# A depthwise 7x7 of 128x128 images: 128x128 bands in fp32r parts, or eight TensorE tiles of 38x32 in fp32

## The chip, the cores and the metric

The kernel runs on one core of a Trainium2 chip. The metric is the device time of one execution in microseconds; the runs before the change took 7332.98, 7333.6 and 7336.73 us, median 7333.6. A profile is one further execution, recorded by the hardware profiler.

## What is computed

A network of four layers on x of shape (4, 64, 128, 128): an encoder and decoder of five levels (128x128 down to 8x8), a gated convolution layer, and two wavelet layers, all in fp32. Each level of the encoder is one block, and the change touches the first line of the first block:

```python
def _block(x, l, K, p):
    C = x.shape[1]
    h = x + _conv(x, p['blk_cpe_w'][l], p['blk_cpe_b'][l], 3, groups=C)
    h = _bn(_pw(h, p['blk_fc1_w'][l], p['blk_fc1_b'][l]), p['blk_fc1_g'][l], p['blk_fc1_be'][l])
    ...
```

That is: for each of 64 channels, a 7x7 filter of its own over four images with a padding of 3, plus x itself (the residual). Its bias is folded into the next step's shift.

## The kernel before

The network is a row of stages, each written as one function with a program for each engine. A stage opens with a barrier of all engines, its engines talk through semaphores, and SyncE waits at its end until the last store has landed; the next stage opens behind that. So stages don't overlap. Between stages, tensors lie in HBM: `hx[l]` is the input of level l with a border of 3 zeros (134x134 at level 0), `cpe[l]` the result of the depthwise step. The stage ahead of the change is the 3x3 convolution `conv3x3` ("conv0"), the one behind it `pointwise_threshold` ("fc0_").

`cpe_bands` (lines 380 to 496) computes level 0. It works one channel at a time, with the 128 image rows on the partitions and 4 images x 128 columns = 512 in the free dimension. The sum over the 7 row offsets is a product with a banded 128x128 matrix; the 7 column offsets dw are 7 such matrices, applied to x shifted by dw columns, and they add up in one PSUM bank. The bands are made on the host (`bands`, array `band0`) and loaded.

To multiply in fp32 at the rate of fp32r, both operands are cut in two: ScalarE copies x and band to fp32r (`x_high`, `band_high`, lines 451 and 452), GpSimd subtracts that from the original (`split_low`, line 68), and TensorE sums high x high, high x low and low x high: 3 x 7 = 21 matmuls of 128x128x512 a channel (line 481). VectorE adds the centre of x to the bank and writes `out` (line 495). SyncE issues all transfers: 4 channels make a turn, with 4 loads of x (lines 418), one of the bands (line 420) and 4 stores (line 427); two turns' buffers alternate:

```python
with sp.Fori(0, turns // 2 - 1) as it:
    for e in range(2):
        store(e, it * 2 + e)
        load(e, it * 2 + (e + 2))
```

The stage is opened by `stage`, which lets GpSimd raise each semaphore by START = 1 ahead of the barrier; other stages use `counted`, whose semaphores start at 0 and whose engine programs are unrolled.

Three other pieces of the program are read below. `conv3x3` runs fp32 matmuls on four 64x64 tiles of TensorE (two halves of the partitions by two halves of the output partitions), 24 a call of `products` (line 285). The aggregation of level 0 has `pe_dist` (line 1332), four fp32 matmuls whose outputs are four groups of 32 PSUM partitions. `cpe_tiles` (line 562) is the depthwise step of levels 1 and 2: two 64x64 tiles or four 32x32 tiles on the diagonal, with loads from SyncE and ScalarE.

Of the kernel before, what the change touches and what calls it, by code (L numbers as in the profile page):

```python
# [12 lines left out]
P = 128  # L13
C = 64
# [365 lines left out]
def cpe_bands(nc, name, src, bands, dst, size):  # L380

    H = W = size
    G = P // H
    N = IMG // G  # L390
    CH, turns = 4, C // 4
    in_parts = N * W == BANK

    s_v = src.rearrange("p (m c) h w -> h c (p m) w", m=2)
    d_v = dst.rearrange("p (m c) h w -> h c (p m) w", m=2)
    images = [divmod(m, G) for m in range(IMG)]
    with ExitStack() as ctx:
        sb = lambda nm, shape, dtype=F32: ctx.enter_context(nc.sbuf_tensor(name + nm, shape, dtype))
        x = [sb(f"x{e}", [P, CH, N, W + 6]) for e in range(2)]
        band = [sb(f"band{e}", [P, CH, 7, P]) for e in range(2)]  # L400
        x_high, x_low = ([sb(f"{nm}{k}", [P, N, W + 6], F32R) for k in range(CH if in_parts else 0)] for nm in ("x_high", "x_low"))
        band_high, band_low = ([sb(f"{nm}{k}", [P, 7, P], F32R) for k in range(CH if in_parts else 0)]
                               for nm in ("band_high", "band_low"))
        out = [sb(f"out{e}", [P, CH, N, W]) for e in range(2)]
        acc = [ctx.enter_context(nc.psum_tensor(f"{name}ps{k}", [P, BANK], F32)) for k in range(CH)]
        v = ctx.enter_context(stage(nc, *[f"{nm}_{k}" for nm in ("cut", "split", "summed", "added") for k in range(CH)],
                                    *pair_names("loaded", "stored"), "bands_zeroed"))
        block = v[0]
        cut, split, summed, added = (v[1 + CH * q:1 + CH * (q + 1)] for q in range(4))
        loaded, stored = v[1 + 4 * CH:3 + 4 * CH], v[3 + 4 * CH:5 + 4 * CH]  # L410
        zeroed = v[-1]


        @block.sync
        def _(sp):
            def load(e, turn):
                for m, (q, g) in enumerate(images):
                    sp.dma_start(x[e][g * H:(g + 1) * H, :, q, :], s_v[3:H + 3, bass.ds(turn * CH, CH), m, :]).then_inc(loaded[e], 16)
                for g in range(G):
                    sp.dma_start(band[e][g * H:(g + 1) * H, :, :, g * H:(g + 1) * H], bands[:, bass.ds(turn * CH, CH), :, :])\  # L420
                      .then_inc(loaded[e], 16)

            def store(e, turn):
                for k in range(CH):
                    sp.wait_ge(added[k], START + turn + 1)
                for m, (q, g) in enumerate(images):
                    sp.dma_start(d_v[:, bass.ds(turn * CH, CH), m, :], out[e][g * H:(g + 1) * H, :, q, :]).then_inc(stored[e], 16)

            if G > 1:
                sp.wait_ge(zeroed, START + 2)  # L430
            for e in range(2):
                load(e, e)
            with sp.Fori(0, turns // 2 - 1) as it:
                for e in range(2):
                    store(e, it * 2 + e)
                    load(e, it * 2 + (e + 2))
            for e in range(2):
                store(e, turns - 2 + e)
            for e in range(2):
                sp.wait_ge(stored[e], START + 16 * IMG * (turns // 2))  # L440

        @block.scalar
        def _(act):
            if not in_parts:
                return
            with act.Fori(0, turns // 2) as it:
                for e in range(2):
                    act.wait_ge(loaded[e], START + (it + 1) * (16 * (IMG + G)))
                    for k in range(CH):
                        act.wait_ge(summed[k], START + it * 2 + e)  # L450
                        act.activation(x_high[k][:], x[e][:, k], ACT.Copy).then_inc(cut[k], 1)
                        act.activation(band_high[k][:], band[e][:, k], ACT.Copy).then_inc(cut[k], 1)

        @block.gpsimd
        def _(pool):
            if not in_parts:
                return
            with pool.Fori(0, turns // 2) as it:
                for e in range(2):
                    for k in range(CH):  # L460
                        pool.wait_ge(cut[k], START + it * 4 + (2 * e + 2))
                        split_low(pool, x_low[k][:], x[e][:, k], x_high[k][:]).then_inc(split[k], 1)
                        split_low(pool, band_low[k][:], band[e][:, k], band_high[k][:]).then_inc(split[k], 1)

        @block.tensor
        def _(pe):
            with pe.Fori(0, turns // 2) as it:
                for e in range(2):
                    if not in_parts:
                        pe.wait_ge(loaded[e], START + (it + 1) * (16 * (IMG + G)))  # L470
# [15 lines left out]
        def _(dve):  # L486
            if G > 1:
                for e in range(2):
                    dve.memset(band[e][:], 0.0).then_inc(zeroed, 1)
# [1948 lines left out]
```

## Time and profile before

| | us |
|---|---|
| median of the runs | 7333.6 |
| the profiled execution's own time | 7338.77 |
| its span (first to last instruction) | 7336.9 |
| TensorE busy | 5212.0 (71%) |
| VectorE busy | 5287.3 (72%) |
| ScalarE busy | 4292.9 (59%) |
| GpSimd busy | 3933.6 (54%) |

The busy time is an average over some forty stages with different limits. A stage is read by its window: which engine is busy all through it, and who waits for whom. In the page's slices, each digit is the busy share of a fortieth of the span in tenths. The stage of level 0's depthwise step lies in the second to fourth slice, from 212.6 to 561 us.

### The profile page before, as it was taken

To read this page: it belongs to the slowest core of one execution; us is meant where nothing else is said; L and a number is where in the kernel's file an instruction comes from. 1 tells how busy PE (TensorE), PEld (TensorE's weight loads), DVE (VectorE), ACT (ScalarE), POOL (GpSimd) and SP (SyncE) were. 2 spreads that over 40 slices of the span, in tenths; PEclk is the share of its full clock that TensorE was granted. 3 is DMA by queue.
4 is the path that set the end of the run, shared out by engine and by line. 5 is a ranking of instruction groups with operands and counts; after the bars stand their busy time and mean duration, and the time that the engine had idled before them with its cause. 6 is when DMAs were issued, how large, how long until landed. Compare 5 with 4: busy or idle time off the path is not lost. (4 is left out here: it accounts for less than half of the span.)

```text
span 7336.9 us, 87989 instructions
## 1 busy us (share of the span) xinstructions
PE 5212.0 (71%) x29814; PEld 1849.8 (25%) x30006; DVE 5287.3 (72%) x5867; ACT 4292.9 (59%) x4546; POOL 3933.6 (54%) x1456
## 2 busy tenths in 40 slices
PE   8896776677777677698777774324498757778897
PEld 2672111111111111132311131111132212254462
DVE  7114999999999899765399946434556467687696
ACT  2225999899999899776299932111111312345657
POOL 6563999899999899500299804013475235400000
PEclk9998999999999999999899987557799978899898
DMA  6557111101131101277400052213556869944445
GB/s 192 180 179 230 24 24 34 70 35 24 24 46 24 46 35 46 61 198 181 130 1 12 1 142 40 53 52 115 217 171 172 252 202 255 258 118 144 164 126 195
DMA packets 892914, 820.38 MB, mean 112 GB/s; under 512 B 448274, under 2 KB 778792, under 8 KB 866168
## 3 DMA queue, kind: packets, MB, share of 16 engines
q1 hardware_dynamic: 850168, 802.34, 38.5%
q10 hardware_dynamic: 42368, 13.17, 0.8%
q8 instruction: 217, 3.56, 0.2%
q14 instruction: 161, 1.32, 0.1%
HBM read 510.70 MB, written 304.65 MB: 111 GB/s over the span
## 5 line engine op out<-in xcount | busy, mean ns | idle before, releaser
L1275 POOL TENSOR_TENSOR ag_D<-ag_X 128x2048 f32<-128x2048 f32 (+15 forms) x920 | 2818.5, 3098 | 837.7 <-DMA ag_X<-h 725.2
L1339 PE MATMUL ag_slot<-ag_S,ag_w 128*128 128x512 bf16 x4770 | 1457.1, 385 | 870.8 <-DVE ag_J L1379 783.2
L1379 DVE TENSOR_TENSOR ag_J<-ag_J,ag_slot 128x1024 f32<-128x1024 f32 x1220 | 1431.1, 1214 | 84.6 <-DMA ag_J<-xj 47.1
L1389 DVE SCALAR_TENSOR_TENSOR ag_J<-ag_slot,ag_J 128x1024 f32<-128x1024 f32 (+11 forms) x1660 | 1459.5, 931 | 0.0
L1306 ACT ACTIVATE ag_slot<-ag_D 128x1024 f32<-128x1024 f32 x1240 | 1271.0, 1025 | 163.3 <-DVE ag_J L1389 92.8
L1290 ACT ACTIVATE ag_A<-ag_D 128x2048 f32<-128x2048 f32 x620 | 1174.1, 1894 | 0.0
L1339 PEld LDWEIGHTS ag_slot<-ag_S,ag_w 128*128 128x128 bf16 x4960 | 282.0, 97 | 2263.5 <-DVE ag_J L1379 1366.1
L1332 PE MATMUL ag_dist<-ag_A,ag_given 128*32 128x512 f32 x4960 | 662.4, 606 | 23.6
L274 POOL TENSOR_TENSOR dc_v<-dc_slab 128x1152 f32<-128x1152 f32 (+3 forms) x144 | 316.6, 2233 | 399.1 <-DMA dc_slab<-skip 303.1
L1298 ACT ACTIVATE ag_S<-ag_dist,ag_limit 128x512 bf16<-128x512 f32 x620 | 471.4, 760 | 1.0 <-PE ag_dist L1332 1.0
L274 POOL TENSOR_TENSOR c_v<-c_slab 128x1152 f32<-128x1152 f32 x96 | 256.0, 2694 | 379.4 <-DMA c_slab<-r 215.8
L285 PE MATMUL dc_mids<-dc_v,dc_w_sum 64*64 64x512 f32 (+2 forms) x2304 | 231.5, 558 | 270.9 <-DVE dc_w_sum L364 270.9
L285 PE MATMUL c_mids<-c_v,c_w_sum 64*64 64x512 f32 x1536 | 203.4, 682 | 172.2 <-DVE c_w_sum L364 111.2
L1587 ACT ACTIVATE gr_g<-gr_f,shift,scale 128x512 f32<-128x512 f32 (+2 forms) x352 | 240.5, 763 | 114.5 <-PE gr_f L1553 114.5
L495 DVE TENSOR_TENSOR cpe_out<-cpe_ps,cpe_x 128x512 f32<-128x512 f32 x64 | 44.2, 691 | 308.8 <-PE cpe_ps L481 308.8
L822 ACT ACTIVATE fc_h<-fc_acc,shift,scale 128x1024 f32<-128x1024 f32 (+2 forms) x46 | 52.5, 1142 | 362.0 <-PE fc_acc L803 362.0
L2014 DVE RECIPROCAL wa_gg<-wa_gg 67x268 f32<-67x268 f32 x128 | 233.5, 1824 | 4.4
L285 PE MATMUL dc_ends<-dc_v,dc_w 64*64 64x512 f32 (+2 forms) x2304 | 224.2, 542 | 1.3 <-issue 1.3
L958 POOL MEMSET agr_J<- 128x1536 f32 (+2 forms) x6 | 3.8, 658 | 402.3 <-POOLq L50 402.3
L481 PE MATMUL cpe_ps<-cpe_x_high,cpe_band_high 128*128 128x512 f32 x448 | 180.3, 402 | 32.0 <-POOL cpe_band_low L68 31.7
L309 ACT ACTIVATE dc_out<-dc_out,shift,scale 128x2048 f32<-128x2048 f32 (+2 forms) x24 | 45.7, 1903 | 250.5 <-DVE dc_out L344 250.5
L803 PE MATMUL fc_acc<-fc_x,fc_w 128*128 128x512 f32 (+2 forms) x184 | 89.7, 622 | 137.1 <-DMA fc_x<-cpe 137.1
(226 smaller groups left out, 8230.0 us busy)
## 6 DMA issues: line engine op xcount, KB each, us to landing
ag_X<-h SPq DMA_DIRECT2D x18, 2048.0 KB, 12.2
xj<-ag_J SPq DMA_DIRECT2D x18, 2048.0 KB, 7.4
c_mul<-gated SPq DMA_DIRECT2D x128, 256.0 KB, 9.1
wa_x<-r SPq DMA_DIRECT2D x128, 256.0 KB, 2.9
u<-wa_x SPq DMA_DIRECT2D x128, 256.0 KB, 2.4
mn_x<-u SPq DMA_DIRECT2D x64, 512.0 KB, 5.3
cpe_band<-in_band SPq DMA_DIRECT2D x16, 1792.0 KB, 8.4
gr_hj<-h SPq DMA_DIRECT2D x168, 128.0 KB, 2.9
```

The source lines that it names most:

```text
L274: pool.tensor_tensor(diff[k % VS][s][j][:], a, b, op).then_inc(v_made, 1)
L285: mm = nc.tensor.matmul(acc[half(f), m, q, 0:N], weight(j, s, dh, m), rows, start=(s == dh == 0), stop=(s == ns - 1 and dh == 2))
L1275: pool.tensor_tensor(self.tile_part(self.d[u % self.DEPTH][:], u, piece), self.span(g, axis, there, there + hi - lo), self.span(g, axis, l ...
L1290: act.activation(self.a[u % 3][:], self.d[u % self.DEPTH][:], ACT.Abs).then_inc(self.absed, 1)
L1298: act.activation(self.s[u % 3][:], self.dist[u % 2][:], ACT.Sign, bias=self.limit[:, 1 + p:2 + p], scale=self.limit[:, 0:1])\
L1306: act.activation(self.slot[v % self.SLOTS][:].rearrange("c b s -> c (b s)"), self.d[u % self.DEPTH][:, h * self.SUB:(h + 1) * self.SUB], A ...
L1332: mm = self.nc.tensor.matmul(self.dist[u % 2][32 * k:32 * k + 32, :], self.given[:, 8, 0:32], self.a[u % 3][:, k * BANK:(k + 1) * BANK], s ...
L1339: mm = self.nc.tensor.matmul(self.slot[v % self.SLOTS][:, b, :], self.w[:, weights + 2 * h + b, :], self.s[u % 3][:], start=False, stop=Tr ...
L1379: dve.tensor_tensor(best, best, new, ALU.max).then_inc(self.dve_steps, 1)
L1389: dve.scalar_tensor_tensor(out=best, in0=self.slot_part(v, lo, hi), scalar=-1.0, in1=best, op0=ALU.mult, op1=ALU.max)\
L1587: act.activation(g2[b % 2][:, k, :], f_ps[k][:, 0:T], ACT.Gelu, bias=sh(key), scale=sc(key)).then_inc(f_gelu, 1)
L2014: dve.reciprocal(gg[k][:], gg[k][:]).then_inc(gate_made, 1)
```

## The change

`cpe_quarters` takes the place of `cpe_bands` for level 0. The image is cut into NBLK = 4 blocks of RB = 32 output rows. A block needs K = 38 input rows, and its banded matrix for one dw is 38x32, the same for all four blocks. Two channels are worked at once, in a step k of 32: channel k on the partitions 0 to 37 (g = 0) and channel 32 + k on 64 to 101 (g = 1). So a step is 7 x 4 x 2 = 56 fp32 matmuls with 38 rows, 32 output partitions and 512 columns; block b writes the PSUM partitions 32b to 32b + 31 of bank g. There is no splitting into parts, so ScalarE computes nothing. Four pairs of PSUM banks are a ring.

The residual is added to the taps: GpSimd adds a 38x32 shifted identity (`eye`) to the tap matrix of dw = 3, once for each channel, as soon as its quarter of the taps is there; VectorE then only copies the two banks of a step to `out`.

For each channel and step x is loaded in five transfers: 48 rows for each of the first three blocks (10 more than the matmul reads) and 32 and 6 rows for the last. SyncE issues those of g = 0, ScalarE those of g = 1, into a ring of XR = 6. The taps come in four quarters of 8 steps, each as two transfers of 38 rows of 7168 B (one for each g), all issued by SyncE, between the loads of x of the first steps. SyncE also issues the stores, two a step, 128 rows each. The load of step k waits until step k - 6 is summed; the matmuls of step k wait for both channels' x, the quarter of the taps with its identity, and the copies of step k - 4.

In SyncE's program, at the stage's opening, the first turns of `cpe_bands` stand so (`cpe0_x0` and `cpe0_x1` are the two turns' buffers):

```order
L1061 UNCONDITIONAL_BRANCH
L414 UNCONDITIONAL_BRANCH
L418 DMA cpe0_x0<-hx0 128x4x134 x4
L420 DMA cpe0_band0<-in_band0 128x3584
L418 DMA cpe0_x1<-hx0 128x4x134 x4
L420 DMA cpe0_band1<-in_band0 128x3584
```

After the change (`cpe0_x0` to `cpe0_x5` are the ring, one step's g = 0 channel each; `in_band0` now holds the taps):

```order
L428 DMA cpe0_eye<-in_eye 38x32 x2
L415 DMA cpe0_w<-in_band0 38x1792 x2
L408 DMA cpe0_x0<-hx0 48x4x134 x3
L408 DMA cpe0_x0<-hx0 32x4x134
L408 DMA cpe0_x0<-hx0 6x4x134
L408 DMA cpe0_x1<-hx0 48x4x134 x3
L408 DMA cpe0_x1<-hx0 32x4x134
L408 DMA cpe0_x1<-hx0 6x4x134
L415 DMA cpe0_w<-in_band0 38x1792 x2
L408 DMA cpe0_x2<-hx0 48x4x134 x3
L408 DMA cpe0_x2<-hx0 32x4x134
L408 DMA cpe0_x2<-hx0 6x4x134
```

The same pattern, x of a step and then a quarter of the taps, goes on for steps 3 and 4, so that all four quarters of the taps stand ahead of the x of step 4.

In ScalarE's program, at the stage's opening, `cpe_bands` has its conversions, a pair for each channel behind the wait for the turn's loads:

```order
L450 ISA
L451 ACTIVATE cpe0_x_high0<-cpe0_x0 128x536
L452 ACTIVATE cpe0_band_high0<-cpe0_band0 128x896
L451 ACTIVATE cpe0_x_high1<-cpe0_x0 128x536
L452 ACTIVATE cpe0_band_high1<-cpe0_band0 128x896
```

After the change ScalarE issues the g = 1 channel's x of one step after the other:

```order
L464 UNCONDITIONAL_BRANCH
L408 DMA cpe0_x0<-hx0 48x4x134 x3
L408 DMA cpe0_x0<-hx0 32x4x134
L408 DMA cpe0_x0<-hx0 6x4x134
L408 DMA cpe0_x1<-hx0 48x4x134 x3
L408 DMA cpe0_x1<-hx0 32x4x134
L408 DMA cpe0_x1<-hx0 6x4x134
```

No taps stand between them, and six steps' x are issued before the first wait. In TensorE's program 21 matmuls to a bank become 56 to a pair of banks; the two halves of the partitions alternate from one matmul to the next, and a tile's next matmul comes eight places later.

The diff, with the removed lines of `cpe_bands` left out:

```diff
-def cpe_bands(nc, name, src, bands, dst, size):
...
+def cpe_quarters(nc, name, src, taps, eye, dst):
+    H = W = SIZE[0]
+    NBLK, RB = 4, 32
+    K = RB + 6
+    KS = C // 2
+    XR, OR, RING, WQ = 6, 4, 4, 4
+    KW = KS // WQ
     s_v = src.rearrange("p (m c) h w -> h c (p m) w", m=2)
     d_v = dst.rearrange("p (m c) h w -> h c (p m) w", m=2)
+    rows = lambda g: slice(g * C, g * C + K)
+    parts = [(b, 0, 48) for b in range(NBLK - 1)] + [(NBLK - 1, 0, 32), (NBLK - 1, 32, K - 32)]
     with ExitStack() as ctx:
+        sb = lambda nm, shape: ctx.enter_context(nc.sbuf_tensor(name + nm, shape, F32))
+        w = sb("w", [P, KS, 7, RB])
+        one = sb("eye", [P, RB])
+        x = [sb(f"x{k}", [P, NBLK, IMG, W + 6]) for k in range(XR)]
+        out = [[sb(f"out{k}{g}", [P, IMG, W]) for g in range(2)] for k in range(OR)]
+        acc = [[ctx.enter_context(nc.psum_tensor(f"{name}ps{k}{g}", [P, BANK], F32)) for g in range(2)] for k in range(RING)]
+        block, *v = ctx.enter_context(counted(nc, "centred", "summed", "copied_0", "copied_1", "eye_loaded",
+                                              *[f"w_loaded_{q}" for q in range(WQ)], *[f"x_loaded_{k}" for k in range(XR)],
+                                              *[f"stored_{k}" for k in range(OR)]))
+        centred, summed, copied, eye_loaded = v[0], v[1], v[2:4], v[4]
+        w_loaded, x_loaded, stored = v[5:5 + WQ], v[5 + WQ:5 + WQ + XR], v[5 + WQ + XR:]
+        there = lambda k: 0 <= k < KS
+        def load_rows(queue, k, g):
+            for b, first, count in parts:
+                queue.dma_start(x[k % XR][g * C + first:g * C + first + count, b],
+                                s_v[b * RB + first:b * RB + first + count, g * KS + k, :, :]).then_inc(x_loaded[k % XR], 16)
         @block.sync
         def _(sp):
+            def load_w(q):
+                for g in range(2):
+                    sp.dma_start(w[rows(g), q * KW:(q + 1) * KW], taps[:, g * KS + q * KW:g * KS + (q + 1) * KW, :, :])\
+                      .then_inc(w_loaded[q], 16)
+            def load(k):
+                reach(sp, summed, k - XR + 1)
+                load_rows(sp, k, 0)
+            def store(k):
+                for g in range(2):
+                    sp.wait_ge(copied[g], k + 1)
+                    sp.dma_start(d_v[:, g * KS + k, :, :], out[k % OR][g][:]).then_inc(stored[k % OR], 16)
+            for g in range(2):
+                sp.dma_start(one[rows(g), :], eye).then_inc(eye_loaded, 16)
+            load_w(0)
+            for k in range(KS + XR - 1):
+                if there(k):
+                    load(k)
+                if 1 <= k < WQ:
+                    load_w(k)
+                if there(k - XR + 1):
+                    store(k - XR + 1)
+            for k in range(OR):
+                sp.wait_ge(stored[k], 32 * (KS // OR))
+        @block.gpsimd
+        def _(pool):
+            pool.wait_ge(eye_loaded, 32)
+            for k in range(KS):
+                if k % KW == 0:
+                    pool.wait_ge(w_loaded[k // KW], 32)
+                for g in range(2):
+                    pool.tensor_tensor(w[rows(g), k, 3, :], w[rows(g), k, 3, :], one[rows(g), :], ALU.add).then_inc(centred, 1)
+        @block.tensor
+        def _(pe):
+            for k in range(KS):
+                pe.wait_ge(centred, 2 * k + 2)
+                pe.wait_ge(x_loaded[k % XR], 16 * 2 * len(parts) * (k // XR + 1))
+                for g in range(2):
+                    reach(pe, copied[g], k - RING + 1)
+                for dw in range(7):
+                    for b in range(NBLK):
+                        for g in range(2):
+                            a = acc[k % RING][g][b * RB:(b + 1) * RB, :].rearrange("h (m w) -> h m w", w=W)
+                            mm = nc.tensor.matmul(a, w[rows(g), k, dw, :], x[k % XR][rows(g), b, :, dw:dw + W],
+                                                  start=(dw == 0), stop=(dw == 6))
+                mm.then_inc(summed, 1)
         @block.scalar
         def _(act):
+            for k in range(KS):
+                reach(act, summed, k - XR + 1)
+                load_rows(act, k, 1)
         @block.vector
         def _(dve):
+            for k in range(KS):
+                dve.wait_ge(summed, k + 1)
+                reach(dve, stored[k % OR], 32 * (k // OR))
+                for g in range(2):
+                    dve.tensor_copy(out[k % OR][g][:].rearrange("h m w -> h (m w)"), acc[k % RING][g][:]).then_inc(copied[g], 1)
...
@@ -2233,7 +2213,7 @@
         conv3x3(nc, "conv0", [a.x], a.conv0_w, hx[0], 3, S0, ACT.Identity, 1.0, raw("conv0_b"))
         for l in range(LEVELS):
             if l < 1:
-                cpe_bands(nc, f"cpe{l}_", hx[l], a.band[l], cpe[l], SIZE[l])
+                cpe_quarters(nc, f"cpe{l}_", hx[l], a.band[0], a.eye, cpe[l])
             elif l < 3:
                 cpe_tiles(nc, f"cpe{l}_", hx[l], a.band[l], cpe[l], SIZE[l])
             else:
@@ -2318,6 +2298,15 @@
             h = g + dh - 3
             if 0 <= h < size:
                 out[h, :, :, g] = w[:, 0, dh, :]
+    return out
+def taps_of_rows(w, rows):
+    out = np.zeros((rows + 6, C, 7, rows), np.float32)
+    for o in range(rows):
+        for dh in range(7):
+            out[o + dh, :, :, o] = w[:, 0, dh, :]
     return out
@@ -2340,7 +2329,11 @@
         arrays[f"dec_w{i}"] = conv_taps(L("dec_w")[i])
     arrays["conv1_w"] = conv_taps(M("conv1_w"))
     arrays["conv2_w"] = conv_taps(M("conv2_w"))
-    for l in range(3):
+    arrays["band0"] = taps_of_rows(L("blk_cpe_w")[0], 32)
+    eye = np.zeros((38, 32), np.float32)
+    eye[3:35] = np.eye(32)
+    arrays["eye"] = eye
+    for l in range(1, 3):
         arrays[f"band{l}"] = bands(L("blk_cpe_w")[l], SIZE[l])
     for l in range(3, LEVELS):
         arrays[f"cpe_w{l}"] = both(L("blk_cpe_w")[l].reshape(C, 49))
@@ -2423,6 +2416,7 @@
         aps[name] = nc.dram_tensor(f"in_{name}", v.shape, mybir.dt.from_np(v.dtype), kind="ExternalInput").ap()
     a.x, a.conv0_w, a.d0_w, a.conv1_w, a.conv2_w = aps["x"], aps["conv0_w"], aps["d0_w"], aps["conv1_w"], aps["conv2_w"]
     a.dec_w = [aps[f"dec_w{i}"] for i in range(4)]
+    a.eye = aps["eye"]
     a.band = [aps[f"band{l}"] for l in range(3)]
     a.cpe_w = [None] * 3 + [aps[f"cpe_w{l}"] for l in range(3, LEVELS)]
     a.cpe_b, a.fc1_w, a.tab, a.raw = aps["cpe_b"], aps["fc1_w"], aps["tab"], aps["raw"]
```

## Rows read from the trace of the kernel before

**Rows 1.** The page's slices, 183 us each: busy tenths, granted clock

```profile
PE   8896776677777677698777774324498757778897
...
PEclk9998999999999999999899987557799978899898
DMA  6557111101131101277400052213556869944445
```

**Rows 2.** A window in the stage's middle, with its columns

```profile
core 0: us, PE busy (x) PEld busy (x) DVE busy (x) ACT busy (x) POOL busy (x), PEclk, DMA share, GB/s
300.00:400.00 100.00, 99.58 (x420) 78.58 (x419) 13.83 (x20) 28.76 (x40) 67.28 (x40) 1.00 0.60 196
```

**Rows 3.** Groups by line, 212 to 560 us

```profile
L481 PE MATMUL cpe_ps<-cpe_x_high,cpe_band_high 128*128 128x512 f32 x448 | 180.3, 402 | 32.0 <-POOL cpe_band_low L68 31.7
...
L495 DVE TENSOR_TENSOR cpe_out<-cpe_ps,cpe_x 128x512 f32<-128x512 f32 x64 | 44.2, 691 | 308.8 <-PE cpe_ps L481 308.8
```

**Rows 4.** Timeline of the stage's start and end: start us, us, engine, line

```profile
212.64 2.04 SPq L418 DMA_DIRECT2D cpe_x<-hx  x4
...
228.76 0.79 PE L481 MATMUL cpe_ps<-cpe_x_high,cpe_band_high 128*128 128x512 f32 x1 [29.47 <-POOL cpe_band_low L68]
...
553.65 0.40 PE L481 MATMUL cpe_ps<-cpe_x_high,cpe_band_low 128*128 128x512 f32 x1
...
554.87 2.38 SPq L427 DMA_DIRECT2D cpe<-cpe_out  x4
561.00 0.36 SPq L784 DMA_DIRECT2D fc_w<-in_fc_w  x1
```

**Rows 5.** Timeline of TensorE in conv0, four 64x64 tiles

```profile
70.37 5.32 PE L285 MATMUL conv0ends<-conv0v,conv0w 64*64 64x512 f32 x48
...
75.52 5.32 PE L285 MATMUL conv0mids<-conv0v,conv0w_sum 64*64 64x512 f32 x48
```

**Rows 6.** Timeline of TensorE, level 0's aggregation, four 128x32 tiles

```profile
1002.52 1.07 PE L1332 MATMUL ag_dist<-ag_A,ag_given 128*32 128x512 f32 x8
```

**Rows 7.** Timeline of TensorE, level 2's depthwise, four 32x32 tiles

```profile
4354.18 24.56 PE L562 MATMUL cpe_ps<-cpe_x,cpe_band 32*32 32x128 f32 x770 [14.90 <-DMA cpe_x<-hx]
```

**Rows 8.** DMA traffic, 545 to 561 us: four stores of 128 rows

```profile
DMA packets 2113, 1.06 MB, mean 66 GB/s; under 512 B 64, under 2 KB 2112, under 8 KB 2112
q1 hardware_dynamic: 2112, 1.05, 22.1%
```

**Rows 9.** DMA traffic, 262.5 to 266 us: bands alone

```profile
DMA packets 98, 1.18 MB, mean 336 GB/s; under 512 B 16, under 2 KB 16, under 8 KB 16
q1 hardware_dynamic: 98, 1.18, 79.2%
```

**Rows 10.** DMA traffic, 3482 to 3520 us: level 1's depthwise, two queues

```profile
DMA packets 13244, 7.53 MB, mean 198 GB/s; under 512 B 12958, under 2 KB 12958, under 8 KB 12958
q1 hardware_dynamic: 6596, 5.73, 79.4%
q10 hardware_dynamic: 6645, 1.76, 31.9%
```

**Rows 11.** DMA traffic of one store of 36 rows, and its window

```profile
DMA packets 48, 0.24 MB, mean 70 GB/s; under 512 B 12, under 2 KB 12, under 8 KB 48
taps<-mt_out ACTq DMA_DIRECT2D x1, 237.7 KB
...
5880.00:5880.50 0.50, 0.00 (x0) 0.00 (x0) 0.00 (x0) 0.00 (x0) 0.00 (x0) 1.00 0.77 189
```

**Rows 12.** Windows after TensorE's first matmul of the stage

```profile
229.00:233.00 4.00, 4.00 (x10) 3.13 (x11) 0.00 (x0) 0.33 (x1) 4.00 (x3) 0.50 0.29 122
233.00:252.00 19.00, 19.00 (x78) 15.06 (x78) 2.44 (x4) 4.85 (x7) 15.87 (x10) 0.95 0.00 1
```

**Rows 13.** What SyncE waited for at the stage's opening and at the next

```profile
SPq L50 <- PEq L50: 2.1, 1, 2.1
...
SPq L1060 <- PEq L1060: 0.5, 1, 0.5
```

More of the change, by code:

```diff
@@ L377, in _ @@
                     join(k)
-def cpe_bands(nc, name, src, bands, dst, size):
[L388 to L392, printed above, removed]
+def cpe_quarters(nc, name, src, taps, eye, dst):
[5 more added lines that the diff above has]
+    KW = KS // WQ
     s_v = src.rearrange("p (m c) h w -> h c (p m) w", m=2)
     d_v = dst.rearrange("p (m c) h w -> h c (p m) w", m=2)
-    images = [divmod(m, G) for m in range(IMG)]
+    rows = lambda g: slice(g * C, g * C + K)
+    parts = [(b, 0, 48) for b in range(NBLK - 1)] + [(NBLK - 1, 0, 32), (NBLK - 1, 32, K - 32)]
@@ L397, in cpe_bands @@
     with ExitStack() as ctx:
[L398 to L410, printed above, removed]
@@ L415, in _ @@
         def _(sp):
[L416 to L440, printed above, removed]
+            def load_w(q):
+                for g in range(2):
+                    sp.dma_start(w[rows(g), q * KW:(q + 1) * KW], taps[:, g * KS + q * KW:g * KS + (q + 1) * KW, :, :])\
+                      .then_inc(w_loaded[q], 16)
@@ L442, in _ @@
         @block.scalar
         def _(act):
[L444 to L470, printed above, removed]
-                    for k in range(CH):
-                        if in_parts:
-                            pe.wait_ge(split[k], START + it * 4 + (2 * e + 2))
-                            products = ((band_high[k], x_high[k]), (band_high[k], x_low[k]), (band_low[k], x_high[k]))
-                        else:
-                            products = ((band[e][:, k], x[e][:, k]),)
-                        pe.wait_ge(added[k], START + it * 2 + e)
-                        a = acc[k][:, 0:N * W].rearrange("h (m w) -> h m w", w=W)
-                        for dw in range(7):
-                            for q, (b, rows) in enumerate(products):
-                                mm = nc.tensor.matmul(a, b[:, dw, :], rows[:, :, dw:dw + W], start=(dw == q == 0),
-                                                      stop=(dw == 6 and q == len(products) - 1))
-                        mm.then_inc(summed[k], 1)
+            for k in range(KS):
+                reach(act, summed, k - XR + 1)
+                load_rows(act, k, 1)
@@ L485, in _ @@
         @block.vector
         def _(dve):
-            if G > 1:
-                for e in range(2):
-                    dve.memset(band[e][:], 0.0).then_inc(zeroed, 1)
-            with dve.Fori(0, turns // 2) as it:
-                for e in range(2):
-                    dve.wait_ge(stored[e], START + it * (16 * IMG))
-                    for k in range(CH):
-                        dve.wait_ge(summed[k], START + it * 2 + (e + 1))
-                        dve.tensor_tensor(out[e][:, k], acc[k][:, 0:N * W].rearrange("h (m w) -> h m w", w=W),
-                                          x[e][:, k, :, 3:W + 3], ALU.add).then_inc(added[k], 1)
+            for k in range(KS):
[3 more added lines that the diff above has]
+                    dve.tensor_copy(out[k % OR][g][:].rearrange("h m w -> h (m w)"), acc[k % RING][g][:]).then_inc(copied[g], 1)
```

1 line of the change is left out of this document (removed).

## The prediction

> **What bounds the kernel now.** I read the page's slices first. TensorE is busy 8 or 9 tenths in the first three slices of 183 us, while the 16 DMA engines stand at 5 to 7 tenths and the granted clock is at 9 [rows 1]. Stage by stage, the depthwise 7x7 of level 0 has TensorE busy for the whole of its middle, at the full clock of 2.4 GHz, with the DMA engines at 0.60 [rows 2]. The groups say who waits: VectorE idles 308.8 us for TensorE's sums, TensorE only 32 us for its operands, nearly all of it the start [rows 3]. So the stage ends with TensorE, and nothing outside it overlaps it: its first load is issued at 212.64, its matmuls run from 228.76 to 554.05, its stores follow, and the next stage's first load is issued at 561.00 [rows 4]. The first load to the last matmul is 341.4 us, and that stretch alone is changed. It is 4.7% of the span, and no more than that can be won.
>
> **TensorE's work.** It loses 64 channels x 21 = 1344 fp32r matmuls of 128x128 (325.3 us) and gets 32 steps of 56 fp32 matmuls of 38x32. An fp32 matmul shows as two records in this trace: conv0's 24 per call show as 48. So each of the eight tiles has 14 records a step. What is a round of eight records worth? The nearest row is conv0's, with four 64x64 tiles side by side: 48 records in 75.52 - 70.37 = 5.15 us, 12 rounds of **0.429 us** [rows 5], which is the time of one record's 512 columns; four tiles thus cost what one does. Four column tiles on the same rows, each streaming other data, also overlap: 8 records in 1.07 us, two rounds of about 0.43 and a tail [rows 6]. The new tiles are these two patterns crossed. A round of eight needs a record and its weight load each 54 ns; level 2's 32x32 tiles issue 770 in 24.56 us, 32 ns each [rows 7]. So I take 0.429: a step is 14 x 0.429 = **6.0 us**. The ends: never less, as a tile's own records follow each other; at the upper end eight tiles go four at a time, 12.0 us.
>
> **The transfers.** What is moved changes more than the matmuls. Removed are 29.4 MB of 128x128 bands; they become 2.2 MB of taps. The rows of x are read with their halo: 48+48+48+32+6 = 182 rows instead of 128, so 182 x 4 x 64 = 46,592 packets of 536 B instead of 32,768; the stores stay 32,768 of 512 B. Prices of a packet: four stores alone take 2048 packets in 22.1% of 16 us x 16 engines, 27.6 ns each [rows 8]; a 14,336 B packet of the bands takes about 0.54 us (82 of them are 79.2% of 3.5 x 16) [rows 9], so 0.27 us for a taps row of 7168 B. With two queues at work, as the new stage has, level 1 shows 12,958 small packets and 286 large ones in 38 us (608 us of 16 engines, whose shares by queue add up to over 100%, so none was idle): (608 - 154)/12,958 = 35 ns each [rows 10]. I take **36 ns**, nearest to that; ends 27.6 and 45. A step's 2 channels are then, on the engines with most, 96 packets in and 64 out (the 6-row pieces fall on some engines only): 160 x 0.036 = 5.8 us, just under TensorE's 6.0. SyncE's 7 issues a step, at 0.5 to 0.6 us each [rows 4], take 4 us: covered, with ScalarE issuing the other half and no longer doing activations.
>
> **The taps.** They are what I expect to be late. A transfer of 36 rows shows 48 packets, 12 of them small, and 0.77 of the engines busy, where four stores of 128 rows show 64 small ones, 16 each [rows 8, 11]: one small packet per engine used, so 36 rows went over 12 engines, the largest divisor up to 16. By that pattern 38 rows go over **two**. The trace has no 38-row transfer; the ends are 16 engines (5 us in all) and one (82 us). On two, each of the 8 transfers puts 19 rows x 0.27 = 5.1 us on the same two engines, 41 us in all. The Trainium skill, "DMA: Bandwidth & Descriptors", in its section on why a DMA increments its semaphore by 16, gives the same choice of engines as a rule, under which 38 gives 2; the row of 36 agrees with it. If instead all transfers were spread alike, the result would be the first rival's.
>
> SyncE issues taps 0, x 0, x 1, taps 1, x 2, taps 2, x 3, taps 3, x 4 in that order. So on those engines, ahead of step 4, stand the taps (41.0 us), SyncE's x of steps 0 to 4 (240 packets, 8.6) and, taking turns with them, ScalarE's x of steps 0 to 8 (432 packets, 15.6): 65.2, with about 1.8 for the first packet's start and the report of the last: step 4 begins 67 us after the first issue. Step 0 begins at about 18 (10.3 of taps 0, 4.8 for 48 packets of SyncE's x and 86 of ScalarE's that take turns with both, 1.0 for issuing the identity, 1.8), against 16.1 now [rows 4]. Without the wait step 4 would begin at 42, so some 25 us are lost at steps 2, 3 and 4. From there TensorE has the slower pace: 28 x 6.0 = 168.2.
>
> **Small terms.** TensorE's first matmuls after idling run at a granted clock of 0.50, the 1.2 GHz level, till about 233, and over the next 19 us it is 0.95 [rows 12], as if another 1.9 us of them were at half: 6.1 us at half pace, 3.0 lost. The new stage pays that after the last wait (earlier ones lie in the waits): +3.0. The stage is opened with `counted`, without the GpSimd increments of `stage`: SyncE waited 2.1 us there and 0.5 at a `counted` one [rows 13]: -1.6. At the end a second PSUM copy (+0.7, as VectorE's add [rows 3]) stands against two store issues less and half the bytes: -1.0 in all. GpSimd's 64 additions of the identity to the middle tap are 38x32 each, follow the taps of their quarter at once, and are steps ahead of TensorE from then on: nothing.
>
> **Sum.** New: 67 + 168.2 + 3.0 - 1.6 = 236.6 against 341.4, so -104.8; with the end -105.8. The profiled execution took 7338.8 us (span 7336.9), which gives 7233; it lies 5.2 above the median of the runs, 7333.6, and from that I predict **7228**.
>
> **Rivals.** (1) The taps are no hindrance (spread over all engines, or drained much faster by two). Step 0 begins at about 8, no wait follows: 8 + 192.2 + 3.0 - 1.6 = 202, time 7193. Against it: the row of 36. (2) A round of eight costs more than a round of four. The mechanism: eight tiles' starts and ends no longer hide in each other, and each round costs what one of a short burst does, 1.07/2 = 0.535 us [rows 6]. Step 7.5; 67 + 28 x 7.5 + 3.0 - 1.6 = 278, time 7270. For it: no row has eight tiles; against it: conv0's rounds show no such loss. The Trainium skill, "TensorE: Matmul & The Clock Gate", in its part on packing small matmuls, gives a measured 10.6 times for 16 tiles, that is a loss of a third; applied to 8 tiles (an estimate) it would make a step 9.1 us and the time about 7314. (3) The DMA engines become the bound: packets of 536 B on two queues cost 45 ns. Then 160 x 0.045 x 32 = 230, plus the taps' 41, less the last stores (9), plus start and last step (8): 270, less the 1.6 of the opening, time 7260. For it: 36 ns is within 4% of the limit (37.5). Against: single-queue prices of 28. (4) **Slower**: the tiles do not run eight at a time, since two row tiles of four column tiles each want eight streams at once, but four. Steps of 12.0 hide the taps: 18 + 32 x 12.0 + 1.4 = 404, +62, time 7395. It decides from 10.1 us a step, 0.72 a round. Against it: both halves of the pattern overlap in the rows.
>
> **How the numbers follow.** Forecast (7210 to 7245) 0.58; rival 1 0.12; rival 2 0.09; rival 3 0.10; rival 4 0.05; the rest (0.06) lies between 7245 and 7330. The range 7188 to 7274 takes in rivals 1 to 3 and leaves out 0.11, and with the unsharp edges some 0.15 to 0.2. A measurement here tells 0.2%, 15 us, from no change: faster 0.94, same 0.01, slower 0.05.
>
> **What would show it.** Steps of 6.0 us between VectorE's pairs of copies after the fourth; waits of TensorE for taps or x before steps 2, 3 and 4 and none of note later; the weight loads in groups of eight each 0.43 us; taps landing 10 us apart while the DMA share is low; packets with few small ones for the taps. I am wrong if the stage is evenly slower than 6 us a step (rival 2, or 3 if TensorE waits for x), if step 4 begins before 45, or if records of eight tiles come in two batches of four.

## The result, and the profile after the change

The changed kernel takes **7413.97 us** (median of 4, 7399.01 to 7421.03) beside 7333.29 us for the kernel before: ratio 1.0106, 95% interval 1.0092 to 1.0121. It is slower by 1.1% where 1.4% less was predicted. The profiled execution took 7419.36 us, its span is 7417.5.

The page of the changed kernel, slices and groups, against [rows 1, 3]:

```profile
PE   8798677677777677699677774224398747778897
...
PEclk9557999999999999999899986557699979889898
...
L460 PE MATMUL cpe_ps<-cpe_x,cpe_w 38*32 38x512 f32 x3584 | 383.0, 1057 | 37.5 <-POOL cpe_w L447 37.5
...
L476 DVE COPY cpe_out<-cpe_ps 128x512 f32<-128x512 f32 x64 | 41.2, 686 | 378.3 <-PE cpe_ps L460 378.3
```

Read the PEclk row first. The second to fourth slices hold the stage; they stood at 9, 9 and 8 and now read 5, 5 and 7. TensorE is as busy in them as before, and VectorE waits for it as before: the stage still ends with TensorE, at half the clock. Windows of the stage (the columns are those of [rows 2]):

```profile
206.00:233.00 27.00, 0.00 (x0) 0.00 (x0) 0.00 (x0) 0.00 (x0) 2.43 (x10) 0.50 0.61 145
...
240.00:260.00 20.00, 20.00 (x200) 5.97 (x192) 2.58 (x4) 0.00 (x0) 3.94 (x16) 0.50 0.36 91
...
300.00:400.00 100.00, 100.00 (x944) 29.60 (x936) 10.31 (x16) 0.00 (x0) 0.00 (x0) 0.50 0.51 121
```

All eight windows from 206 to 620 us read 0.50. TensorE is busy 100.00 of 100 us, the DMA engines 0.51, and no window reaches the 2.4 GHz level that the stage before the change had in its middle [rows 2]. Next, the timelines of weight loads, of VectorE, of TensorE, of SyncE and of GpSimd:

```profile
400.18 0.25 PEld L460 LDWEIGHTS cpe_ps<-cpe_x,cpe_w 38*32 38x32 f32 x8 [0.60 <-issue]
401.04 0.25 PEld L460 LDWEIGHTS cpe_ps<-cpe_x,cpe_w 38*32 38x32 f32 x8 [0.60 <-issue]
...
257.69 1.29 DVE L476 COPY cpe_out<-cpe_ps 128x512 f32<-128x512 f32 x2 [10.66 <-PE cpe_ps L460]
269.64 1.29 DVE L476 COPY cpe_out<-cpe_ps 128x512 f32<-128x512 f32 x2 [10.66 <-PE cpe_ps L460]
...
233.45 48.24 PE L460 MATMUL cpe_ps<-cpe_x,cpe_w 38*32 38x512 f32 x448 [34.22 <-POOL cpe_w L447]
285.01 334.76 PE L460 MATMUL cpe_ps<-cpe_x,cpe_w 38*32 38x512 f32 x3136 [3.32 <-POOL cpe_w L447]
...
624.79 0.35 SPq L764 DMA_DIRECT2D fc_w<-in_fc_w  x1
...
229.90 5.07 POOL L447 TENSOR_TENSOR cpe_w<-cpe_w,cpe_eye 38x32 f32<-38x32 f32 x16 [43.67 <-DMA cpe_w<-in_band]
```

The weight loads come in groups of eight, one group each 0.853 us. Twice 0.43 is 0.86, so this is what a round of eight records costs at half the clock. The eight loads stand together and not in two groups of four; experiment 1 settles that by its step. A step is 11.95 us between VectorE's pairs of copies, 14 rounds. The matmuls end at 619.77, and the next stage's first load is issued at 624.79 against 561.00 [rows 4]: **+63.8 us** in the stage. The other 16.8 us of the spans' difference come after it. There no work was changed; experiment 7 asks whether they belong to the change.

One trap is in these rows: the wait of 3.32 us before 285.01, step 4's, is put down to GpSimd. But step 4's taps lie in the first quarter, and GpSimd was through with that quarter by 235. What was still missing at 285 was step 4's x, which stands in SyncE's queue behind all the taps.

### The profile page after: what moved, and what is told of

Same layout as the page of the kernel before. It is cut to its first block and busy times, and to the rows that moved or that the text cites. A ratio compares the mean times of both kernels' runs of the same rounds, so it can differ in the third digit from the quotient of the medians.

```text
span 7417.5 us, 92264 instructions
## 1 busy us (share of the span) xinstructions
PE 5320.8 (72%) x32246; PEld 1712.7 (23%) x32246; DVE 5282.7 (71%) x5867; ACT 4200.3 (57%) x4418; POOL 3730.6 (50%) x1392
## 5 line engine op out<-in xcount | busy, mean ns | idle before, releaser
L1319 PE MATMUL ag_slot<-ag_S,ag_w 128*128 128x512 bf16 x4960 | 1499.6, 385 | 832.1 <-DVE ag_J L1359 765.0
L274 POOL TENSOR_TENSOR c_v<-c_slab 128x1152 f32<-128x1152 f32 x96 | 236.9, 2497 | 401.9 <-DMA c_slab<-r 198.2
L460 PE MATMUL cpe_ps<-cpe_x,cpe_w 38*32 38x512 f32 x3584 | 383.0, 1057 | 37.5 <-POOL cpe_w L447 37.5
L476 DVE COPY cpe_out<-cpe_ps 128x512 f32<-128x512 f32 x64 | 41.2, 686 | 378.3 <-PE cpe_ps L460 378.3
```

Of the source, the lines that this page charges most:

```text
L274: pool.tensor_tensor(diff[k % VS][s][j][:], a, b, op).then_inc(v_made, 1)
L460: mm = nc.tensor.matmul(a, w[rows(g), k, dw, :], x[k % XR][rows(g), b, :, dw:dw + W], start=(dw == 0), stop=(dw == 6))
L1319: mm = self.nc.tensor.matmul(self.slot[v % self.SLOTS][:, b, :], self.w[:, weights + 2 * h + b, :], self.s[u % 3][:], start=False, stop=Tr ...
```

## Experiments

Three theories stood for the clock. **A**: tiles that use 38 of their 64 rows are what keeps the granted clock at 0.50. **B**: it is the cold, starved start (late taps, then waits). **C**: it is the shape, eight tiles of 32 columns in turn. Each ratio is to the kernel before, run beside the experiment; its medians lay between 7332.9 and 7338.8 us. The edits are shown shortened, against the changed kernel unless another is named.

**1. 64 rows in the matmuls, taps of 64 rows.** The rows past 38 hold zero taps, and x is zeroed in the ring at the start (six memsets on VectorE, for which the first loads of x wait), so the result is the same. The taps are padded to 64 rows on the host.

```diff
+    used = lambda g: slice(g * C, g * C + (64, 64)[g])
+    held = lambda g: slice(g * C, g * C + 64)
-    sp.dma_start(w[rows(g), ...], taps[...])
+    sp.dma_start(w[held(g), ...], taps[...])
-    matmul(a, w[rows(g), k, dw, :], x[k % XR][rows(g), b, :, dw:dw + W], ...)
+    matmul(a, w[used(g), k, dw, :], x[k % XR][used(g), b, :, dw:dw + W], ...)
+    for k in range(XR):
+        dve.memset(x[k][:], 0.0).then_inc(zeroed, 1)
```

Expected:

> The matmuls of the stage use all 64 rows of each half instead of 38: the taps are padded with 26 rows of zeros, so they are loaded as transfers of 64 rows, and the rows of x beyond the loaded ones are zeroed once. The result is the same. Theory A (rows): the changed kernel's stage stays at a granted clock of 0.50 because its tiles use 38 of 64 rows; then the clock here rises to 1.00, a step takes 14 x 0.429 = 6.0 us instead of 11.95, and with taps that no longer go over two engines the time is about 7200 (7190 to 7215). Theory B (a cold and starved start): the clock never rises because the stage begins after 35 us without matmuls and its first steps wait for late taps; here the taps come early too, so B allows the same, and the run k38_taps64 must tell. Theory C (shape): eight tiles of 32 columns are what keeps it low; then the clock stays 0.50, steps 11.95, time about 7400.

Measured: 7205.86 us, ratio 0.9828 (0.9812 to 0.9844). Windows, then VectorE's timeline:

```profile
212.00:225.00 13.00, 3.71 (x40) 1.28 (x48) 9.53 (x6) 0.00 (x0) 3.94 (x16) 0.50 1.11 234
225.00:235.00 10.00, 10.00 (x184) 3.21 (x176) 1.29 (x2) 0.00 (x0) 3.96 (x16) 0.96 1.11 219
...
300.00:400.00 100.00, 100.00 (x1866) 68.11 (x1856) 20.70 (x33) 0.00 (x0) 0.00 (x0) 1.00 0.93 216
...
407.43 1.29 DVE L484 COPY cpe_out<-cpe_ps 128x512 f32<-128x512 f32 x2 [4.75 <-PE cpe_ps L466]
413.46 1.29 DVE L484 COPY cpe_out<-cpe_ps 128x512 f32<-128x512 f32 x2 [4.75 <-PE cpe_ps L466]
```

The clock rises some 4 us after the first matmul and stays. Steps are 6.04 us, the 14 x 0.43 of the forecast. The same eight tiles in the same order: C is out, and so are two batches of four.

**2. 38 rows in the matmuls, taps of 64 rows.** Only the loads of experiment 1, so the start isn't starved.

```diff
+    held = lambda g: slice(g * C, g * C + 64)
-    sp.dma_start(w[rows(g), ...], taps[...])
+    sp.dma_start(w[held(g), ...], taps[...])
```

> Only the taps' transfers change: 64 rows (26 of them zeros that no matmul reads) instead of 38; the matmuls keep 38 rows. Theory A: clock stays 0.50, steps of 11.95 us; TensorE starts some 8 to 12 us earlier and the wait of 3.3 us at step 4 is gone, so the time falls from 7414 to about 7400. Theory B: the clock rises to 1.00 soon after the start, time about 7200. Theory C: as A.

Measured: 7391.85 us, ratio 1.0082 (1.0064 to 1.0101). TensorE's timeline:

```profile
222.71 207.61 PE L462 MATMUL cpe_ps<-cpe_x,cpe_w 38*32 38x512 f32 x1944 [25.03 <-POOL cpe_w L449]
```

No wait at all, and still 0.50 in every window and 11.95 us a step. B, as a full account, is out too.

**3. 64 rows in the matmuls, taps of 38 rows.** The padding of the matmuls with the changed kernel's own loads of taps; the taps' buffers are zeroed as well.

```diff
+    used = lambda g: slice(g * C, g * C + (64, 64)[g])
-    matmul(a, w[rows(g), k, dw, :], x[k % XR][rows(g), b, :, dw:dw + W], ...)
+    matmul(a, w[used(g), k, dw, :], x[k % XR][used(g), b, :, dw:dw + W], ...)
```

> 64 rows in the matmuls as in k64_taps64, but the taps come in transfers of 38 rows and VectorE zeroes the rows beyond. This is the changed kernel at the clock that the prediction assumed. Theory A: clock 1.00 outside the waits, steps of 6.0 us; TensorE waits for taps before steps 2 to 4 (landings 16 to 20 us apart, as in the changed kernel), step 4 begins 70 to 75 us after the first issue, and the time is 25 to 35 us above k64_taps64, about 7230. Theory B: the waits for the taps are back, so the clock stays 0.50 and the time is about 7410. Theory C: about 7410.

Measured: 7244.01 us, ratio 0.9883 (0.9865 to 0.9902). TensorE's timeline, and two windows:

```profile
231.45 14.23 PE L467 MATMUL cpe_ps<-cpe_x,cpe_w 64*32 64x512 f32 x224 [33.76 <-POOL cpe_w L454]
250.04 9.14 PE L467 MATMUL cpe_ps<-cpe_x,cpe_w 64*32 64x512 f32 x112 [4.36 <-DMA cpe_x<-hx]
265.87 8.06 PE L467 MATMUL cpe_ps<-cpe_x,cpe_w 64*32 64x512 f32 x112 [6.69 <-DMA cpe_x<-hx]
281.84 48.69 PE L467 MATMUL cpe_ps<-cpe_x,cpe_w 64*32 64x512 f32 x856 [7.91 <-POOL cpe_w L454]
...
250.00:270.00 20.00, 13.27 (x160) 4.05 (x168) 1.29 (x2) 0.00 (x0) 5.62 (x23) 0.68 0.35 94
...
300.00:400.00 100.00, 100.00 (x1864) 42.93 (x1856) 21.41 (x34) 0.00 (x0) 0.00 (x0) 1.00 0.97 231
```

This is the schedule that the prediction described, at the clock that it took: waits before steps 2, 3 and 4, then 6.04 us a step. The clock falls at the waits (0.68 in 250 to 270 us), and these 64-row matmuls bring it back. The next stage's load is issued at 458.43, 102.6 us earlier than before; the prediction had 105.8. Against experiment 1 (424.44) the 38-row taps cost 34.0 us in the stage; the medians differ by 38.2, where 25 to 35 were expected.

**4. 64 rows for g = 0, 38 for g = 1** (taps of 64 rows), against experiment 1.

```diff
-    used = lambda g: slice(g * C, g * C + (64, 64)[g])
+    used = lambda g: slice(g * C, g * C + (64, 38)[g])
```

> As k64_taps64, but the channels of the upper half of the partitions (g = 1) use 38 rows, those of the lower half 64: 102 of 128 rows are in use instead of 76 or 128. Theory A says only that more rows raise the clock; if it is a matter of degree or of each half is open: clock 1.00 and about 7200, or 0.50 and about 7400, or something between. Theories B and C: as in k64_taps64.

Measured: 7210.09 us, ratio 0.9831 (0.9802 to 0.9859), two runs. Steps are 6.04 us, and the next stage's load is issued at 425.5:

```profile
300.00:400.00 100.00, 100.00 (x1867) 63.60 (x1858) 21.77 (x34) 0.00 (x0) 0.00 (x0) 1.00 0.92 220
```

Padding half of the tiles is enough.

**5. 48 rows in the matmuls and in the taps**, against experiment 1.

```diff
-    used = lambda g: slice(g * C, g * C + (64, 64)[g])
-    held = lambda g: slice(g * C, g * C + 64)
+    used = lambda g: slice(g * C, g * C + (48, 48)[g])
+    held = lambda g: slice(g * C, g * C + 48)
```

> The 64-row version with 48 rows instead: every tile uses 48 of its 64 rows (96 of the 128 in all), 38 with data and taps and 10 with zero taps, taps loaded for 48 rows; everything else as in k64_taps64. Theory A (the number of rows that the matmuls use sets the granted clock) doesn't say where between 76 of 128 rows (clock 0.50) and 102 of 128 (k64_and_38, clock 1.00) the clock changes, so both outcomes are open: at a clock of 1.00 the steps take 6.04 us, the load of the fully connected weights lands near 425 us and the time is 7200 to 7215; at 0.50 the steps take 11.95 us, it lands near 610 us and the time is 7385 to 7400. I take the first at 0.6. Rows between would be told by steps between. Taps of 48 rows should show no wait of TensorE at steps 2 to 4, as those of 64 rows did; were they to take longer, the taps landing at 217.8, 228.8, 237.5 and 246.3 us there would come later here.

Measured: 7212.85 us, ratio 0.9838 (0.9821 to 0.9854). The load is issued at 425.7, steps are 6.04:

```profile
300.00:330.00 30.00, 30.00 (x567) 11.59 (x554) 6.44 (x10) 0.00 (x0) 0.00 (x0) 1.00 1.06 241
```

Ten rows of zeros in each tile are enough, and with taps of 48 rows TensorE starts as early (221.48) as with 64 (221.29).

**6. Warm first, then 38 rows.** Steps 0 to 7 use 64 rows, the others 38; otherwise as experiment 1.

```diff
+    used = lambda g, k: slice(g * C, g * C + (64 if k < 8 else 38))
```

> Steps 0 to 7 use 64 rows of each tile, as k64_taps64, and steps 8 to 31 use 38 rows, as the changed kernel; the result is the same. Theory A in its strong form (38 of 64 rows hold the clock at 0.50 whatever came before): the clock is 1.00 up to about 275 us and falls to 0.50 after step 8, so 24 steps cost 5.9 us more each, the load of the fully connected weights lands near 424.4 + 142 = 566 us and the time is about 7347. The weaker form (38 rows only fail to raise a clock that has stood low, and keep one that is up): the clock stays at 1.00, steps of 6.04 to the end, the load near 424.4 us and the time 7205 to 7210. I take the strong form at 0.7.

Measured: 7211.66 us, ratio 0.9833 (0.9817 to 0.985); the load at 426.8. TensorE's timeline and a window:

```profile
251.77 170.03 PE L466 MATMUL cpe_ps<-cpe_x,cpe_w 64*32 64x512 f32 x3138 [1.77 <-issue]
...
360.00:400.00 40.00, 40.00 (x753) 27.28 (x744) 9.02 (x14) 0.00 (x0) 0.00 (x0) 1.00 0.85 195
```

(The first line joins the last 64-row steps and all the 38-row ones, under the shape of its first record.) The form of A that I gave 0.7 is **wrong**: 24 steps of 38-row tiles, 145 us without a pause, ran at a clock of 1.00. By themselves such tiles don't lower it; in experiment 2 they only failed to raise it. The pause of 1.77 us here lies among 64-row matmuls and left no mark.

**7. The changed kernel again.**

> The changed kernel, run again beside the others. Of its 80.6 us over the kernel before, 63.8 lay in the level-0 stage and 16.8 in later stages that the change does not touch, where the granted clock of sparse TensorE stretches came out lower. If those 16.8 us are chance of one execution, they vary here: the load of the fully connected weights lands again within 1 us of 624.8, steps are 11.95 us, and the rest of the span differs by several us from 7417.5 - 624.8 = 6792.7. If they belong to the change (a stage that starts later meets another phase), the rest is again within 2 us of 6792.7. Time 7390 to 7420.

Measured: 7406.03 us, ratio 1.0105 (1.0086 to 1.0124). The load is issued at 622.2, 2.6 us earlier than in the first profile where within 1 us was expected, and 6780.5 us follow it, where the first profile had 6792.7, and the kernel before 6775.9. Over all fourteen profiled executions of this study, the same code behind that load took 6769.4 to 6792.7 us. So the 16.8 us are not a steady cost. Some of them may be one. If each version's load is taken to be issued when its profile shows it (an estimate, as it moved by 2.6 us here), the median behind the load is 6772.0 us over 34 executions of the kernel before and 6781.1 us over 36 of the changed versions (experiments 1 to 7, 9, 10 and 12), some 9 us more, the padded ones included. Their cause is open. Where the profiles can be laid side by side, the first part of it appears in level 2's aggregation, whose sparse matmuls had a granted clock of 0.67 in 4515 to 4535 us, against 1.00 in the same work before (4450 to 4470 us).

**8. One warm step.** As 6, with `k < 1`.

> Step 0 alone uses 64 rows of each tile, steps 1 to 31 use 38 as in the changed kernel; taps of 64 rows, so nothing waits. What warm8_then_k38 left standing is theory A in its weak form: 38-row matmuls don't bring a clock of 0.50 up, but keep one of 1.00 up. In the 64-row version the clock rose at about 225.6 us, inside step 0 (its first matmul began at 221.3). So here it is 1.00 from then to the end of the stage, steps 6.04 us, the load of the fully connected weights near 425 us, time 7200 to 7215. The rival is a slow decay: the clock of warm8_then_k38 stayed up because eight steps had gone ahead; then here it falls somewhere in steps 1 to 31, steps become 11.95 us and the load lands between 430 and 610 us.

Measured: four runs of 7362.55, 7364.23, 7368.95 and **7208.75** us. TensorE's timeline, then windows around the pause, of the profiled one (7364.23):

```profile
242.98 7.12 PE L466 MATMUL cpe_ps<-cpe_x,cpe_w 38*32 38x512 f32 x127 [0.45 <-issue]
251.52 39.41 PE L466 MATMUL cpe_ps<-cpe_x,cpe_w 38*32 38x512 f32 x361 [1.42 <-issue]
...
249.00:250.00 1.00, 1.00 (x23) 0.15 (x8) 0.00 (x0) 0.00 (x0) 0.78 (x4) 1.00 1.14 243
...
251.00:252.00 1.00, 0.48 (x8) 0.38 (x15) 0.00 (x0) 0.00 (x0) 0.77 (x4) 0.68 1.22 230
252.00:256.00 4.00, 4.00 (x42) 1.84 (x34) 1.29 (x2) 0.00 (x0) 0.74 (x3) 0.50 1.21 277
```

The clock holds into step 3. Then TensorE is idle 1.42 us, two records before the step's end, and behind that the clock falls and stays at 0.50 in all windows up to 560 us. One run of the four escaped; in the other three the expectation missed. Its rival, a slow decay, would allow a load at 592.9; but the fall comes at the pause, which suggests the pause as the cause. Experiment 6 speaks against a decay, and experiment 11 makes a pause on purpose. The profile names no releaser for it ("issue"). The DMA traffic of the same kernel from 248 to 252 us has a hint:

```profile
DMA  9999999999999999999999999999999999999999
...
q8 instruction: 1, 0.02, 2.0%
```

One packet of instructions, the only one over 8 KB, is on its way while the DMA engines are at full load, and the pause of 1.42 us stands 127 records of matmuls behind that of 0.45 us. Instructions that come late are a possible cause; this is argued, not shown.

**9. Two warm steps, and the changed kernel's own taps** (38 rows, two engines). As 3, with `k < 2`.

> Steps 0 and 1 use 64 rows, steps 2 to 31 use 38, and the taps are loaded as in the changed kernel (38 rows, two DMA engines), so that TensorE waits 4 to 8 us ahead of steps 2, 3 and 4 as k64_taps38 did (4.36, 6.69 and 7.91 us), with the clock at 0.68 to 0.83 around the waits there and back at 1.00 from 300 us on. If a wait of 4 to 8 us lowers the clock and 38-row matmuls can't bring it back, the steps from 2, 3 or 4 on take 11.95 us to the end: 28 steps x 5.9 = 165 us over k64_taps38, the load of the fully connected weights near 458 + 155 to 165 = 613 to 624 us, time 7390 to 7410. If 38 rows keep or regain the clock after such a wait, the load lands near 458 us and the time is about 7244. I take the first at 0.65.

Measured: 7401.85 us, ratio 1.0102 (1.0085 to 1.012); the load at 623.8. Windows:

```profile
235.00:260.00 25.00, 20.36 (x288) 6.31 (x280) 2.58 (x4) 0.00 (x0) 3.94 (x16) 0.77 0.35 95
260.00:280.00 20.00, 16.15 (x152) 4.05 (x136) 1.32 (x3) 0.00 (x0) 3.95 (x16) 0.50 0.51 125
```

The clock falls at the first wait, before step 2, and with 38 rows it never returns, where experiment 3 with its 64 rows and the same kind of waits got it back: as slow as the changed kernel.

**10. The reverse of 6**: 38 rows up to step 7, then 64 (`64 if k >= 8 else 38`).

> The reverse of warm8_then_k38: steps 0 to 7 use 38 rows, steps 8 to 31 use 64, taps of 64 rows. The clock is 0.50 with steps of 11.95 us for steps 0 to 7 and rises a few us into step 8, with steps of 6.04 us after it. The load of the fully connected weights then lands near 610 - 24 x 5.9 + 4 = 472 us, time about 7253. If the long stretch at 0.50 had a cause of its own (a throttle that started with the stage), the clock would stay at 0.50 past step 8 and the load land near 610 us.

Measured: 7250.55 us, ratio 0.9892 (0.9871 to 0.9914); the load at 469.2. Windows:

```profile
300.00:318.00 18.00, 18.00 (x184) 5.39 (x176) 1.29 (x2) 0.00 (x0) 0.00 (x0) 0.50 0.38 84
318.00:326.00 8.00, 8.00 (x136) 2.67 (x128) 1.71 (x3) 0.00 (x0) 0.00 (x0) 0.84 0.64 165
326.00:400.00 74.00, 74.00 (x1384) 27.41 (x1376) 16.32 (x26) 0.00 (x0) 0.00 (x0) 1.00 0.91 217
```

Step 8 begins at 318. TensorE was as busy before it as behind it; only the rows in use differ, and the clock rises within the step.

**11 and 12. A pause alone.** Ahead of step 16, TensorE waits for VectorE's copies of step 15; in 11 the kernel is that of experiment 6, in 12 that of experiment 1.

```diff
-    reach(pe, copied[g], k - RING + 1)
+    reach(pe, copied[g], k - RING + 1 if k != 16 else k)
```

> warm8_then_k38 with one pause: ahead of step 16 TensorE waits for the copies of step 15, some 1.5 us, in a stretch of 38-row steps that otherwise ran at a clock of 1.00 to the end. In warm1_then_k38 the clock fell to 0.50 right behind an idle time of 1.42 us at 250 us and never came back in 110 us of dense 38-row matmuls; here the same must show at about 323 us, if an idle time of that size is what lowers it: steps 8 to 15 of 6.04 us, steps 16 to 31 of 11.95 us, 16 x 5.9 = 94.6 us more, the load of the fully connected weights near 427 + 95 = 522 us and the time about 7306. If the clock of warm1_then_k38 fell for another cause (the loads of x and taps beside it, or time since step 0), it stays at 1.00 here: the load near 428 us, time 7210 to 7215.

> The same pause ahead of step 16 in the version whose tiles use 64 rows throughout. If the pause lowers the clock at all, the 64-row matmuls bring it back within a few us (4.3 us of work at 0.50 at the start of the stage in k64_taps64, 1.1 us idle at 249 us there left no mark): 1.5 to 5 us more than k64_taps64, the load of the fully connected weights at 426 to 430 us, time 7207 to 7215. The two runs then differ by some 90 us for the same pause of 1.5 us.

Measured for 11: median 7307.4 us of ten runs, eight of them 7299.70 to 7316.10, two 7205.35 and 7215.20. For 12: 7210.96 us, ratio 0.9837 (0.982 to 0.9854). Experiment 11, TensorE's timeline and windows:

```profile
324.68 190.26 PE L466 MATMUL cpe_ps<-cpe_x,cpe_w 38*32 38x512 f32 x1792 [1.47 <-DVE cpe_out L484]
...
320.00:322.00 2.00, 2.00 (x48) 1.12 (x37) 0.00 (x0) 0.00 (x0) 0.00 (x0) 1.00 1.11 296
...
326.00:328.00 2.00, 2.00 (x32) 0.94 (x24) 0.00 (x0) 0.00 (x0) 0.00 (x0) 0.50 1.11 321
...
400.00:500.00 100.00, 100.00 (x944) 37.60 (x936) 10.31 (x16) 0.00 (x0) 0.00 (x0) 0.50 0.33 78
```

Experiment 12:

```profile
325.83 97.03 PE L466 MATMUL cpe_ps<-cpe_x,cpe_w 64*32 64x512 f32 x1792 [1.47 <-DVE cpe_out L484]
...
326.00:328.00 2.00, 2.00 (x41) 0.76 (x36) 0.00 (x0) 0.00 (x0) 0.00 (x0) 1.00 1.09 285
...
340.00:400.00 60.00, 60.00 (x1122) 43.02 (x1114) 12.82 (x20) 0.00 (x0) 0.00 (x0) 1.00 0.86 205
```

The same 1792 records behind the same 1.47 us take 190.26 us with 38 rows and 97.03 us with 64. For the 38-row version the pause is the only edit between 7211.66 and 7307.4 us. Without it none of the four executions of experiment 6 lost the clock; with it eight of ten did.

So A stands in this form: **dense matmuls on 38 of each tile's 64 rows leave the granted clock where it is, apart from pauses, which can lower it; those on 48 or 64 rows bring it back to 1.00.** The changed kernel enters its stage behind 34 us without a matmul, at 0.50, and has nothing in it that raises the clock. Theory B is half right: a start at full clock helps (experiment 6), but pauses like those of experiments 8, 9 and 11 can lose it again. What in the chip measures this wasn't tried, and neither was other data, nor a row count between 38 and 48.

## Why the prediction was wrong

- **The failed step: "So I take 0.429: a step is 14 x 0.429 = 6.0 us."** Its price came from conv0's four tiles, which use all 64 rows of each [rows 5] and run at full clock (1.00 from 50 to 70 us). The new tiles kept the clock at 1.2 GHz. A step was 11.95 us: 28 x (11.95 - 6.0) = +166.6 us, which alone turns -105.8 into a loss. The prediction treated the clock as a cost of the start ("The new stage pays that after the last wait", +3.0), on [rows 12], where the matmuls used 128 rows. It had no rival in which the clock stays down. Rival 4 gave nearly the measured step (12.0) for another reason, tiles four at a time, which the step of 6.04 us in experiment 1 refutes.
- **The reconciliation.** From 212.64, where the sum begins, to the last matmul it is 619.77 - 212.64 = 407.1 us, against 236.6 predicted: +170.5. Of that, 166.6 are the steps, 74.1 - 67 = 7.1 the later begin of step 4, and -3.0 the start's term, which no longer exists apart. The end was -1.9 instead of -1.0. That leaves +63.8.
- **Eight tiles side by side: right.** At full clock a round of eight costs 0.43 us (experiment 1), so the mechanisms of rivals 2 and 4 fall. The Trainium skill, "TensorE: Matmul & The Clock Gate", section "Measured speedup vs the span model", has a measured speedup of 10.6 for 16 tiles; these eight, in a long stream, show no such loss (6.04 us a step).
- **Late taps: right, with luck in the size.** 38-row taps cost 34.0 us against 64-row ones; predicted were 34.6, the difference between the sum and rival 1 (236.6 - 202). But both ends came later than summed, and the difference hides it: in experiment 3 step 0 began 22.1 us after the first issue (18 predicted) and step 4 72.5 us (67), in experiment 1 step 0 began after 11.3 us (8). The quarters of taps landed 16 to 20 us apart in the changed kernel, not the 10 that the prediction named as a sign. That two engines carried them is inferred from these times; no run shows the engines one by one. The 34.0 us agree with the rule of the Trainium skill, "DMA: Bandwidth & Descriptors", section on why a DMA increments its semaphore by 16, by which 38 rows go over two engines. Rival 1's condition, with 64 rows in the matmuls, is what experiment 1 makes: 7206 us, where rival 1 had 7193.
- **The DMA price: right.** In experiment 1, 43,325 packets take 0.93 of 100 us x 16 engines, 34 ns each (36 taken); rival 3 falls.
- **GpSimd's additions and the end: right.** The 64 additions take 15.8 us in all, 246 ns each, and delay nothing.
- **With the clock as taken**, experiment 3 (the changed kernel with 64 rows in its matmuls) measured 7244.0 us, inside 7188 to 7274 and 16 us above the forecast of 7228; 3.2 of them lie in the stage (105.8 - 102.6).

## What to carry to other kernels

A duration taken from another stage is a duration at that stage's clock, and how much of the array a matmul uses is part of what must be alike. Where small tiles leave many of their rows unused, look at the granted clock in the first windows of the stage; if it stays at 0.50 under a busy TensorE, pad the stationary tile with rows of zeros, and have the rows of the moving tile that meet them written (here x is zeroed once, at the start). It costs no TensorE time: a step took 6.04 us with 38, 48 and 64 rows at a clock of 1.00. Here 48 or 64 rows instead of 38 gave 7206 to 7213 us, 1.6 to 1.7% less than the kernel before, where the changed one lost 1.1%. Of that, 34.0 us come from loading the taps with 64 rows instead of 38 (experiments 1 and 3).

## What the runs showed of the hardware

- TensorE busy 100% in a window isn't TensorE at its full clock: 0.50 was granted through 335 us of unbroken work. The Trainium skill, "TensorE: Matmul & The Clock Gate", section "Part 1: The HAM clock gate", ties the clock to how busy the engine has been recently; by the busy share in these rows (100.00 of 100 us at 0.50) the trace does not agree.
- The effect has a memory. The same 38-row matmuls ran at 1.00 for 145 us where the clock was up (experiment 6) and at 0.50 where it was down.
- A pause of 1.47 us was enough to lose it in experiment 11, in eight of ten runs. So one kernel has two times here, 7205 to 7215 and 7300 to 7316, and a median over few runs can hide one of them. The same pause left no mark with 64 rows.
